# First attention of a four-part decoder kernel: key and query stacks transposed by the DMA crossbar

## The edit

In the first attention the sync queue transposes each tile's key stack and query stack straight from SBUF to SBUF with a transposing DMA, in place of the eight TensorE transposes and the copy out of PSUM of each. The transposes are issued at the step that prepares the stack (`CROSS_LAG = layer`, 0 here), behind the maxima of tile i-3, keys first, and each signals one of two semaphores by the parity of the tile. TensorE's first score pass waits for these, and so does ScalarE before it writes a stack again. The second attention keeps its way (`CROSSED[1]` is False).

```diff
@@ -104,6 +104,8 @@
 
 MOVED = (True, True)
 
+CROSSED = (True, False)
+
 
 def start_stage(nc, io, m, sem, fill_constants, make_spread, clear_values, w):
 
@@ -355,7 +357,9 @@
     TL, SL, EL, VL = (n + L for n in (1, 2, 3, 4)) if layer else (1, 2, 3, 5)
     FL, STATS = VL + 1, VL + 3
     last_lag = STATS
+    CROSS_LAG = layer
     moved = MOVED[layer]
+    crossed = CROSSED[layer]
     unit = scale * scale if layer else -1.0
 
     passes = ((VL, 1), (EL, 0)) if layer else ((VL - 1, 0), (VL - 1, 1))
@@ -435,6 +439,7 @@
         q_turn, k_turn, m_turn = sem("q_turn"), sem("k_turn"), sem("m_turn")
         q_copied, k_copied, m_copied = sem("q_copied"), sem("k_copied"), sem("m_copied")
         max_in = [[sem(f"max_in{half}_{n}") for n in range(2)] for half in range(2)]
+        q_in, k_in = ([sem(f"{name}_in{n}") for n in range(2)] for name in ("q", "k"))
         scores_ok, max_ok, neg_ok = sem("scores_ok"), sem("max_ok"), sem("neg_ok")
         scores_t_ok, exp_ok, v_ok = sem("scores_t_ok"), sem("exp_ok"), sem("v_ok")
         values_ok, evicted, out_ok, rsum_ok, out_read, fin_ok = (sem(n) for n in (
@@ -505,19 +510,36 @@
 
             @block.sync
             def _(sp):
-                def step(t, u):
-                    if moved:
-                        sp.wait_ge(m_copied, t + 1)
-                        for half in range(2):
-                            row = half * SLOT + 3 * DH
-                            sp.dma_start(q_turned[row:row + 1, u % 4, :, :],
-                                         neg_max_t[half * PAIRS:(half + 1) * PAIRS, u % 2, :]).then_inc(max_in[half][u % 2], 16)
-                    if layer and t >= FIRST_PIECE:
-                        if t == FIRST_PIECE:
+                def send_maxima(t, u):
+                    sp.wait_ge(m_copied, t + 1)
+                    for half in range(2):
+                        row = half * SLOT + 3 * DH
+                        sp.dma_start(q_turned[row:row + 1, u % 4, :, :],
+                                     neg_max_t[half * PAIRS:(half + 1) * PAIRS, u % 2, :]).then_inc(max_in[half][u % 2], 16)
+
+                def cross(dst, stack, u, slots, signal):
+                    sp.dma_start_transpose(dst[:, u % 4, :, :],
+                                           stack[:, u % slots, :, :, :].rearrange("p h a d -> p (h a d)")).then_inc(signal[u % 2], 16)
+
+                def step(i, u):
+                    if crossed:
+                        if inside(i - EL, TILES):
+                            send_maxima(i - EL, (u - EL) % UNROLL)
+                        if inside(i - CROSS_LAG, TILES):
+                            t, ut = i - CROSS_LAG, (u - CROSS_LAG) % UNROLL
+                            sp.wait_ge(kl_ok, t + 1)
+                            reach(sp, scores_t_ok, (t - 4) * 2 + 2)
+                            cross(k_turned, k_stack, ut, KR, k_in)
+                            sp.wait_ge(ql_ok, t + 1)
+                            cross(q_turned, q_stack, ut, 2, q_in)
+                    elif inside(i, TILES):
+                        send_maxima(i, u)
+                    if layer and inside(i, TILES) and i >= FIRST_PIECE:
+                        if i == FIRST_PIECE:
                             sp.wait_ge(cl_ok, 3 * EXPERTS)
-                        load_experts(nc, sp, io, m, t - FIRST_PIECE)
-
-                write_steps(step, UNROLL, TILES, 0)
+                        load_experts(nc, sp, io, m, i - FIRST_PIECE)
+
+                write_steps(step, UNROLL, TILES, EL if crossed else 0)
                 if layer:
                     for loaded in m.expert_loaded[0:3]:
                         sp.wait_ge(loaded, 16 * EXPERTS)
@@ -541,7 +563,10 @@
                     nc.tensor.transpose(neg_turned, neg_max[:, u % 2, :, :].rearrange("p r n -> p (r n)"), m.ident16[:, :]).then_inc(m_turn, 1)
 
                 def do_scores(t, u, p):
-                    if p == 0:
+                    if p == 0 and crossed:
+                        reach(pe, q_in[u % 2], 16 * (t // 2 + 1))
+                        reach(pe, k_in[u % 2], 16 * (t // 2 + 1))
+                    elif p == 0:
                         reach(pe, q_copied, t + 1)
                         reach(pe, k_copied, t + 1)
                     reach(pe, max_ok, t * 2 + p)
@@ -617,7 +642,7 @@
                     def turn_split(t, u):
                         reach(pe, nl_ok, t + 1)
                         reach(pe, cl_ok, t + 1)
-                        reach(pe, k_copied, t - 1)
+                        reach(pe, s_copied if crossed else k_copied, t if crossed else t - 1)
                         for n in range(4 * DC):
                             last = nc.tensor.transpose(turn[:, n * P:(n + 1) * P],
                                                        split[:, u % 2, n // DC, (n % DC) * P:(n % DC + 1) * P], m.ident16[:, :])
@@ -641,7 +666,10 @@
 
                     uT, uS, uE, uV = ((u - lag) % UNROLL for lag in (TL, SL, EL, VL))
                     if run_exps and not layer:
-                        reach(pe, q_copied, min(i - TL, TILES))
+                        if crossed:
+                            reach(pe, m_copied, i - EL)
+                        else:
+                            reach(pe, q_copied, min(i - TL, TILES))
                         turn_maxima(i - EL, uE)
                     if run_exps and layer:
                         if inside(i - 2, TILES):
@@ -654,9 +682,9 @@
                     scores_t_pass(0)
                     if layer and run_out:
                         turn_out(i - FL)
-                    if run_turn and not layer:
+                    if run_turn and not layer and not crossed:
                         turn_k(i - TL, uT)
-                    if run_turn:
+                    if run_turn and not crossed:
                         reach(pe, ql_ok, i - (TL - 1))
                         if run_project:
                             reach(pe, s_copied, i)
@@ -674,7 +702,7 @@
                     if run_scores:
                         do_scores(i - SL, uS, 1)
                     scores_t_pass(1)
-                    if run_turn and layer:
+                    if run_turn and layer and not crossed:
                         turn_k(i - TL, uT)
                     if not layer and run_out:
                         turn_out(i - FL)
@@ -794,26 +822,38 @@
                             reach(act, s_turn, i - 1)
                             nc.scalar.activation(split[:, u % 2, 1, :], m.ctx[:, i, :], ACT.Copy).then_inc(ch_ok, 1)
                         else:
-                            reach(act, k_turn, i - 1)
+                            if crossed and inside(i - 2, TILES):
+                                reach(act, k_in[u % 2], (i - u % 2) * 8)
+                            elif not crossed:
+                                reach(act, k_turn, i - 1)
                             nc.scalar.activation(k_stack[:, u % KR, :, 0:3:2, :], twice(m.ctx[:, i, :]), ACT.Copy).then_inc(kh_ok, 1)
                     if layer and inside(i - 1, TILES):
                         reach(act, q_proj, i)
-                        reach(act, q_turn, i - 2)
+                        if crossed and inside(i - 3, TILES):
+                            reach(act, q_in[(u - 1) % 2], (i - 1 - (u - 1) % 2) * 8)
+                        elif not crossed:
+                            reach(act, q_turn, i - 2)
                         nc.scalar.activation(q_stack[:, (u - 1) % 2, :, 0:2, :], twice(q_ps[:, 0:D]), ACT.Relu).then_inc(qh_ok, 1)
                     if layer:
                         exp_pass(1)
-                    if inside(i - TL, TILES):
+                    if inside(i - TL, TILES) and not crossed:
                         reach(act, k_turn, i - (TL - 1))
                         nc.scalar.activation(k_turned[:, (u - TL) % 4, :, :], k_bank[:, :].rearrange("p (n k) -> p n k", k=P), ACT.Copy).then_inc(k_copied, 1)
                     if not layer:
                         exp_pass(1)
                     if not layer and inside(i, TILES):
                         reach(act, nf_ok, i + 1)
-                        reach(act, q_turn, i - 1)
+                        if crossed and inside(i - 2, TILES):
+                            reach(act, q_in[u % 2], (i - u % 2) * 8)
+                        elif not crossed:
+                            reach(act, q_turn, i - 1)
                         nc.scalar.activation(q_stack[:, u % 2, :, 0:2, :], twice(normed[:, u % 2, :]), ACT.Copy).then_inc(qh_ok, 1)
                     if layer and inside(i - 1, TILES):
                         reach(act, kv_proj, i)
-                        reach(act, k_turn, i - 2)
+                        if crossed and inside(i - 3, TILES):
+                            reach(act, k_in[(u - 1) % 2], (i - 1 - (u - 1) % 2) * 8)
+                        elif not crossed:
+                            reach(act, k_turn, i - 2)
```

## The computation

```python
def reference(x, ctx_1024, g_xattn, g_ffn, ...):
    x = x + jnp.tanh(g_xattn[0]) * _L0_xattn_ref(_layernorm(x, axis=-1), ctx_1024, ctx_1024)
    x = x + jnp.tanh(g_ffn[0]) * _L0_ffn_ref(_layernorm(x, axis=-1), L0_ffn_w1, L0_ffn_conv_w, L0_ffn_conv_b, L0_ffn_w2)
    x = x + jnp.tanh(g_xattn[1]) * _L1_xattn_ref(_layernorm(x, axis=-1), ctx_1024, ctx_1024, L1_xattn_Wq, L1_xattn_Wk, L1_xattn_Wv)
    x = x + jnp.tanh(g_ffn[1]) * _L1_ffn_ref(_layernorm(x, axis=-1), ...)
    return x

def _L0_xattn_ref(q, k, v):        # 16 heads of 16 features
    ...
    scores = jnp.einsum('bqnd,bknd->bnqk', qh, kh) * scale
    probs = jax.nn.softmax(scores, axis=-1)
    out = jnp.einsum('bnqk,bknd->bqnd', probs, vh)
    return out.reshape(b, s, hd)
```

## Baseline

| | before |
|---|---|
| time, median of 3 runs (lowest to highest) | 1651.14 us (1649.59 to 1654.25) |
| profiled execution, span | 1650.3 us |
| mean granted TensorE clock | 0.939 |
| PE busy | 1314.9 us (80%) |
| VectorE (DVE) busy | 1356.3 us (82%) |
| ScalarE (ACT) busy | 1220.5 us (74%) |
| GpSimd (POOL) busy | 892.7 us (54%) |
| HBM traffic over the span | 41 GB/s |

### One profiled run, no edit

How to read it: one execution, slowest core, us unless ns; L and a number is a source line. 1 busy time by engine, 2 the same in 40 slices (tenths; PEclk the granted TensorE clock), 3 DMA queues, 4 the chain that set the end, 5 groups by cost and what they waited for, 6 DMA issues and landing times. The chain is left out here.

```text
span 1650.3 us, 46085 instructions
## 1 busy us (share of the span) xinstructions
PE 1314.9 (80%) x16924; PEld 967.9 (59%) x16924; DVE 1356.3 (82%) x2826; ACT 1220.5 (74%) x2099; POOL 892.7 (54%) x1075
## 2 busy tenths in 40 slices
PE   1699999946676676666599999999996962999997
PEld 0577777723444444444367676767765851888785
DVE  7799999946888888888589999999982782888885
ACT  1699999969878787784388888888875740666664
POOL 1365655515777777778233443443421475666665
PEclk9999999979999999998699999999996665999999
DMA  9400000063000000000000000000000122233321
GB/s 312 148 4 3 4 3 4 3 195 106 1 1 1 1 1 1 1 1 1 19 3 3 3 3 3 23 22 22 22 3 1 47 95 96 87 97 102 99 75 28
DMA packets 64217, 67.87 MB, mean 41 GB/s; under 512 B 14091, under 2 KB 59663, under 8 KB 64016
## 3 DMA queue, kind: packets, MB, share of 16 engines
q1 hardware_dynamic: 54208, 47.96, 9.9%
q0 software_dynamic: 7440, 17.06, 2.9%
q10 hardware_dynamic: 2368, 0.02, 0.1%
HBM read 35.14 MB, written 32.88 MB: 41 GB/s over the span
## 5 line engine op out<-in xcount | busy, mean ns | idle before, releaser
L776 ACT ACTIVATE a_exp<-a_score_t 128x1024 f32<-128x1024 f32 x256 | 263.4, 1029 | 29.5 <-PE a_score_t L567 28.8
L1161 POOL TENSOR_TENSOR b_hidden<-b_hidden,b_shifted 128x508 f32<-128x508 f32 x128 | 161.6, 1262 | 115.7 <-DVE b_hidden L1011 115.7
L841 POOL TENSOR_TENSOR a_split<-ctx,a_split 128x256 f16<-128x256 f32 x64 | 42.9, 671 | 263.2 <-ACT a_split L795 263.2
L1168 POOL TENSOR_TENSOR b_hidden<-b_hidden,b_scales 128x512 f32<-128x512 f32 x128 | 168.1, 1317 | 2.3 <-ACT b_scales L1143 2.3
L698 DVE TENSOR_REDUCE a_neg_max<-a_score 128x8 f16<-128x1024 f32 x128 | 156.0, 1219 | 2.4 <-PE a_score L552 1.9
L942 PE MATMUL b_hid<-b_x_turned,w1t 128*128 128x512 f16 x512 | 135.5, 389 | 26.9 <-DVE b_hidden L1011 23.6
L695 DVE TENSOR_REDUCE a_maxes<-a_score 128x8 f32<-128x1024 f32 x128 | 155.4, 1214 | 0.5 <-PE a_score L552 0.4
L1351 PE MATMUL e_bank<-e_wt,e_turned 128*128 x1092 | 153.8, 275 | 0.8
L1011 DVE SCALAR_TENSOR_TENSOR b_hidden<-b_hid,taps,b_hidden 128x508 f32<-128x508 f32 x128 | 94.8, 741 | 49.3 <-ACT b_shifted L1123 49.3
L807 ACT ACTIVATE a_k_turned<-a_turn 128x1024 f16<-128x1024 f16 x128 | 130.9, 1022 | 5.6 <-PE a_turn L602 5.6
L964 PE MATMUL b_peaks<-ident,b_hidden 128*128 128x128 f32 x512 | 82.8, 285 | 57.6 <-ACT b_hidden L1103 49.2
(11 more groups left out here) (245 smaller groups left out, 3805.7 us busy)
## 6 DMA issues: line engine op xcount, KB each, us to landing
e_rows<-blank SPq DMA_DIRECT2D x1, 12012.0 KB, 38.7
e_page<-e_rows SPq DMA_DIRECT2D x91, 132.0 KB, 2.1
x<-in_x SPq DMA_DIRECT2D x3, 2048.0 KB, 18.6
ctx<-in_ctx SPq DMA_DIRECT2D x1, 4096.0 KB, 26.9
a_q_turned<-a_neg_max_t SPq DMA_DIRECT2D x256, 2.0 KB
ctx<-in_ctx SPq DMA_DIRECT2D x1, 3072.0 KB, 16.5
a_exp<-in_L_ffn_w SPq DMA_DIRECT2D x2, 1024.0 KB, 9.7
x<-in_x SPq DMA_DIRECT2D x1, 1536.0 KB, 16.1
```

Of the source, the lines that this page charges most:

```text
L776: nc.scalar.activation(exp32[:, u % 2, 2 * p:2 * p + 2, :], score_t[:, :].rearrange("p (g n) -> p g n", g=2), ACT.Exp, scale=DH ** -0.5 / ...
L1161: nc.gpsimd.tensor_tensor(dst, dst, shifted[:, c % 2, :].rearrange("p (t k) -> p t k", k=P)[:, :, 0:P - 1], ALU.add).then_inc(conv_ok, 1)
L1168: nc.gpsimd.tensor_tensor(h, h, scales[:, (u - back) % 2, :], ALU.mult).then_inc(mult_ok, 1)
```

## Forecast, written ahead of the run

The sync queue was to bound the first attention: 2 x 2.1 + 2 x 0.635 = 5.47 us a tile against the engines' 4.34, so 1.13 us more, 72 us over 64 tiles, about 1724 us; range 1605 to 1870 us.

## Measured

Slower: a run takes 1.4% more time than it did.

With the stacks transposed by DMA the kernel takes 1676.5 us (median of 4, 1670.9 to 1677.3) against 1652.2 us before, about 24 us more by the medians; the ratio of the runs is 1.0136, 95% interval 1.0113 to 1.0159. The profiled execution is the shortest of the four: its span of 1669.2 us is 18.9 us longer than that of the kernel before, and what follows divides these 18.9 us.

A forecast was written before the change was run, and what follows sets the result against it.

The forecast's parts named there:

- The prediction's first step: First attention: VectorE and ScalarE set the pace at 4.34 us a tile; removing their copies alone would save 44 us.
- the subtraction: First attention, VectorE: 4.34 us less its 0.68 us copy leaves a limit of about 3.66 us a tile.
- Its second step: First attention, sync queue: two transposes at 2.1 us and two rows of maxima at 0.635 us make 5.47 us a tile.
- That the engines would wait for a queue with too much work: First attention: queue work exceeds the engines' 4.34 us, so they wait, 1.13 us more a tile, 72 us over 64 tiles.
- The rival that the prediction named: Sync queue: transposes hold it only 0.635 us, land within the lead; VectorE's 3.66 us stands, about 1608 us; faster 0.36.

The follow-up runs named there:

- e3: Changed kernel with each DMA transpose moving one 128 x 128 block instead of eight (32 KB instead of 256 KB); 1661.1 us, one run.
- e9: Changed kernel with one-block DMA transposes, only the first row of maxima sent, and sixteen TensorE identity transposes per tile put back; 1641.9 us, ratio 0.9944.
- e6: Changed kernel with normalization and both stacks moved earlier in the step and sixteen TensorE identity transposes per tile put back; 1681.1 us, ratio 1.0167.
- e1: Changed kernel with VectorE's normalization and ScalarE's writing of both stacks moved to the start of the step; 1718.7 us, ratio 1.039.
- e5: Changed kernel with sixteen TensorE transposes of the constant identity per tile put back, their output unread; 1679.9 us, ratio 1.0167.
- e7: Changed kernel with only the first row of maxima sent and sixteen TensorE identity transposes per tile put back; 1658.3 us, ratio 1.0047.
- e8: Changed kernel with only key stacks transposed by DMA, query stacks again through TensorE and VectorE's copy; 1659.8 us, ratio 1.0061.

## Looking back

### Why the prediction had the direction right and the size three times too large

The profiled executions, before and after, differ by 18.9 of the 24 us. The main cause: each tile's two transposes nearly fill the sync queue, and the query transposes reach TensorE too late, so that the steps grow from 4.36 to 4.56 us in place of shrinking (12.5 us over 63 steps); and the stage starts 7.5 us later, with its first two transposes issued, at 49.4 and 57.3 us, while the input loads still run (likely the reason, and not shown). The rest of the program gives 1.1 us back. With only the keys transposed by DMA the steps were 4.33 us again and only the late start was left, at 1.0061 of the time before; the query transposes make the difference of 0.23 us a step.

The prediction's first step, that VectorE and ScalarE set the pace before and that the two copies were worth up to 44 us, held only in part. Both copies went, but the quickest regular step in any run was 3.91 us, not the 3.66 us that the subtraction gave: with transposes of an eighth of the size (most of the stacks is left out), one row of maxima fewer and TensorE's work put back, the kernel took 1641.9 us, with the late start still in it.

Its second step, the sum of the sync queue's work, is where it failed: the price of a transpose was mis-sized. It took 2.1 us for a transpose, from the landing of a load of 132 KB, and got 5.47 us a tile. A transpose holds the queue for 1.24 to 1.33 us when undisturbed and 1.4 us on average, and with the maxima a tile has 4.28 us of queue work. The landing, 3.3 us, is longer than was thought, and the hold is shorter: two different times, where the forecast used one for both. With the measured hold the same sum gives 4.28 us, less than the 4.34 us of the engines, and would have forecast a slightly faster kernel. So the direction came out right partly by luck: the price that was too high stood in for two terms that the sum put at nothing, the queue's waits for late stacks and the late start. That the engines would wait for a queue with too much work held in part: with one of the two rows of maxima left out, 0.635 us less for the queue, the step fell to 4.35 us and the time to 1662.5 us.

What the prediction left out is the way from one query transpose to that of the tile two steps on: landing, scores, maximum, normalization, stack, on average 8.85 us for two tiles, so 4.4 us a step, after which a ready stack stands in the queue for 0.2 us a step more. A queue that is full by the sum alone would show long standing and no waits; this one still waits for stacks for 0.26 us a step. The way stops the step at about 4.3 us even when the queue has time, as the run with one row of maxima and sixteen TensorE transposes of a constant put back showed (4.32 us, clock 1.00, TensorE's weight loads waiting 24 us of 230 for query transposes); transposes of an eighth of the size, with a landing 1.0 us shorter, took the step from there to 4.00 us. A shorter way alone is no help either: with normalization and stacks moved ahead in the step, and the sixteen transposes put back, the way was 7.75 us, but a ready stack stood 1.55 us and the step took 4.63 us. The rival that the prediction named, transposes that hold the queue for 0.635 us and land early enough for the scores, failed on both counts: they hold it for 1.23 us and more, and TensorE waits 35.4 us of 230 for query transposes.

It also left out the start. In the kernel before, TensorE transposes the first tiles while the last 7 MB of the context are still being loaded (344 GB/s from 46 to 58 us). In the changed kernel the first DMA transposes are issued in that stretch: the DMA engines move 347 GB/s, and the first key transpose stands 7.9 us in the queue, where a later one takes 1.24 us. Moving these loads to another queue changed nothing (1675.1 us, first maxima at 66.7 us), and transposing an eighth of the bytes changed little (65.6 us). That the full engines delay the transposes is thus likely and not shown: loading the context later, or transposing the first tiles by TensorE, was not tried.

The lower TensorE clock, 0.95 in the stage after against 1.00 before, looked like the cause of the long steps, but holding it up gained nothing: with sixteen TensorE transposes of a constant put back per tile it was 1.00, the steps above 6.1 us were gone (six of 63 before), and the mean step was 4.59 us. These transposes cost TensorE time of their own, so the clock's price by itself stays open; what a slow stretch took may have been time that TensorE would have waited anyway.

On the rate, the two sizes of transpose give (256 - 32) KB in 3.3 - 2.3 us, an estimate of about 229 GB/s. The rate decided less than the rest: with an eighth of the bytes 2.3 of the 3.3 us of landing and 1.09 of the 1.23 us of hold were still there.

Open: what stretches single transposes to 2 us and more; what holds the step at 3.91 us; how the 0.2 us that a step grew divides between queue and way, which feed each other; and 5 us between the profiled execution and the median, which no trace divides.

### What to carry to other kernels

Price a DMA that replaces engine work by two times, how long it holds its queue (count all that the queue carries per step) and when it lands (walk the dependence back to its own next issue, and divide by the steps of lead); removing copies from two saturated engines was worth nothing here, with 4.28 us of queue work and 4.4 us of way against steps of 4.36 us. A transfer put where an engine did the work may also have to compete with the loads of the start (here the first maxima came 7.5 us later, and the loads are the likely reason), so look at the first tiles too. When an engine with less work shows a lower clock, test that by giving the work back before blaming it: here the clock went from 0.95 to 1.00 and the time didn't fall, while in the kernel with reordered stacks, from 0.78 to 1.00, the step fell by 0.59 us.

### What the runs showed of the hardware

A DMA transpose held the sync queue for at least 1.09 us at 32 KB (e3 and e9) and 1.23 us at 256 KB (the kernel after), against 0.635 us for a plain transfer of 2 KB. The query transposes landed after a median of 2.3 us at 32 KB (e9) and 3.3 us at 256 KB (the kernel after; 4.1 us in e6). From 100 to 330 us the queue of the kernel after moved 26.61 MB in 107,904 packets, all under 512 bytes; the 102 rows of maxima, 0.2 MB, are among them.

The granted clock fell to 0.50 at 155 us in the kernel after, when TensorE had been busy for 0.07, 0.72 and 0.35 us of the three microseconds before; the 32 matmuls of the values then took 1.91 us instead of 1.08. With the reordered stacks (e1) it averaged 0.78 over the stretch from 100 to 330 us, and it came back to 1.00 with TensorE's work put back (e6), 0.59 us a step. It stood at 1.00 over the same stretch wherever the sixteen transposes were put back (e5, e6, e7 and e9), and also in the kernel before and in e8.
